# A fused attention and feed-forward layer on one core: the first chunk's transposes, the hand-over from attention to feed-forward, and the last store

**Trace summary.** The page is one execution under the profiler, slowest core; times in us unless marked ns, Lnnn a source line. Parts: engine busy times, 40 slices in busy tenths (PEclk is TensorE's granted clock), DMA queues, the critical chain, the costliest instruction groups (busy, mean ns, idle before and its releaser), DMA issues. The chain is left out here.

```text
span 1172.1 us, 19801 instructions
## 1 busy us (share of the span) xinstructions
PE 1116.0 (95%) x7290; PEld 635.0 (54%) x7290; DVE 905.6 (77%) x2276; ACT 714.9 (61%) x949; POOL 335.1 (29%) x425
## 2 busy tenths in 40 slices
PE   5999999999999999999999999999999799999998
PEld 4766644444444444444444444444443388888887
DVE  5688898998899899888899989889983055555553
ACT  4544377777767777786776777678677533222332
POOL 3865242142133213214213321421433311111100
PEclk9999999999999999999999999999999899999999
DMA  5898333034005105201500510342001011111101
GB/s 187 251 283 254 127 69 69 6 61 81 7 17 104 27 2 95 47 6 38 105 7 2 109 38 1 66 76 56 7 10 42 19 44 52 54 54 48 45 18 36
DMA packets 135776, 76.80 MB, mean 66 GB/s; under 512 B 91136, under 2 KB 114688, under 8 KB 135680
## 3 DMA queue, kind: packets, MB, share of 16 engines
q1 hardware_dynamic: 135680, 75.53, 26.0%
HBM read 45.62 MB, written 29.36 MB: 64 GB/s over the span
## 5 line engine op out<-in xcount | busy, mean ns | idle before, releaser
L817 ACT ACTIVATE probs<-score_ps 128x1024 f32<-128x1024 f32 (+3 forms) x640 | 537.2, 894 | 173.0 <-PE score_ps L911 167.7
L209 DVE TENSOR_REDUCE part_max<-ring 128x1 f32<-128x512 f32 x768 | 484.4, 684 | 46.0 <-PE ring L188 41.0
L188 PE MATMUL ring<-qk_sb 48*128 48x512 f32 (+3 forms) x1280 | 401.2, 431 | 18.8 <-DVE part_max L209 6.4
L188 PEld LDWEIGHTS ring<-qk_sb 48*128 48x128 f32 x1280 | 193.1, 184 | 308.5 <-DVE part_max L209 153.4
L931 PE MATMUL out_ps<-probs,v_sb 128*32 128x512 f32 (+3 forms) x2560 | 303.0, 546 | 0.0
L911 PE MATMUL score_ps<-qk_sb 50*128 50x512 f32 (+3 forms) x1280 | 252.0, 392 | 4.0 <-ACT probs L817 3.4
L206 DVE CUSTOM_DVE_ANT_0 unread<-ring,mask 128x384 bf16<-128x384 f32 (+3 forms) x512 | 225.8, 486 | 37.3 <-PE ring L188 36.4
L755 POOL TENSOR_SCALAR_AFFINE_SELECT probs<-probs 128x256 f32<-128x256 f32 x256 | 102.8, 408 | 374.9 <-ACT probs L817 372.1
L911 PEld LDWEIGHTS score_ps<-qk_sb 50*128 50x128 f32 x1280 | 140.3, 186 | 50.1 <-ACT probs L817 42.5
L733 POOL TENSOR_TENSOR inv_sum<-ctx_raw,minus_one 128x16 f32<-128x16 f32 x32 | 93.0, 2906 | 175.3 <-ACT ctx_raw L797 175.3
L1122 ACT ACTIVATE silu<-g_ps 128x512 f32<-128x512 f32 x48 | 28.7, 598 | 123.7 <-PE u_ps L1247 123.7
(11 more groups left out here) (121 smaller groups left out, 1106.4 us busy)
## 6 DMA issues: line engine op xcount, KB each, us to landing
qk_sb<-qk_scratch SPq DMA_DIRECT2D x384, 64.0 KB, 2.5
qk_scratch<-qk_sb SPq DMA_DIRECT2D x32, 512.0 KB, 5.4
xt<-in_L_attn_x SPq DMA_DIRECT2D x8, 512.0 KB, 5.9
v_scratch<-v_sb SPq DMA_DIRECT2D x8, 512.0 KB, 5.3
v_sb<-v_scratch SPq DMA_DIRECT2D x32, 128.0 KB, 3.6
ctx_scratch<-ctx_out SPq DMA_DIRECT2D x32, 128.0 KB, 2.0
xr<-in_L_attn_x SPq DMA_DIRECT2D x8, 512.0 KB, 5.1
ctx_now<-ctx_scratch SPq DMA_DIRECT2D x8, 512.0 KB, 4.1
```

What stands on the lines that cost most here:

```text
L188: mm = pe.matmul(bank[:, e * n:(e + 1) * n], ops.q(h, ROWS, slice(q_at, q_at + P)), ops.k(h, ROWS, slice(x * CH, x * CH + n)), start=(e == ...
L209: read = dve.tensor_reduce(to, bank[:, here], AX.X, ALU.max)
L817: act.activation(probs[:, n % PRING, :, lo:CH], score_ps[pair][:, :, lo:CH], ACT.Exp, scale=SCALE).then_inc(probs_done, 1)
```

**Starting point.**

| what | value |
|---|---|
| median of 3 runs | 1177.27 us (1175.45 to 1180.35) |
| profiled execution, its own time | 1174.09 us |
| its span in the profile | 1172.1 us |
| TensorE (PE) busy | 1116.0 us, 95% of the span |
| VectorE (DVE) busy | 905.6 us, 77% |
| ScalarE (ACT) busy | 714.9 us, 61% |
| GpSimd (POOL) busy | 335.1 us, 29% |
| TensorE busy from 0 to 15 us | 1.99 us |
| TensorE busy from 922.7 to 929.3 us | 0.73 us, granted clock 0.76 |
| TensorE busy from 929.3 to 934.0 us | 4.70 us, granted clock 0.61 |

**Computes.**

```python
def attn(x, W_exp, b_exp, W_comp, b_comp):
    q, k, v = split_heads(x @ W_exp + b_exp)          # each [B, 16, S, 16]
    scores = q @ k.T * rsqrt(16)
    scores = scores * mask - 1e10 * (1.0 - mask)      # causal
    ctx = softmax(scores) @ v
    return merge_heads(ctx) @ W_comp + b_comp

def ffn(x, w_gate, w_up, w_down):                     # weights times 1/127
    h = silu(x @ wg.T) * (x @ wu.T)
    return h @ wd.T

x = x + attn(layernorm(x), W_exp, b_exp, W_comp, b_comp)
x = x + ffn(layernorm(x), w_gate, w_up, w_down)
```

**Modification.** There are three edits, and a few names move into a class `Context` so that two blocks can use them.

1. Start. TensorE runs six matmuls (128x512) whose result nobody reads, once the fill of `unit0.qk` with ones is done. It then transposes the first chunk tile by tile, as each of the four tiles has been normalised. The first group of products is ordered by term instead of by half: two high x high products wait for the high parts, two with the low part of w for that, and only the last two for the low parts of x. GpSimd no longer waits for the biases ahead of the first two inverse deviations, and VectorE normalises chunk 1 after the low part of the first q tile instead of ahead of it.
2. Hand-over. The last context's transposes, its copy by ScalarE, its division on GpSimd and its store are done in the block of `feed`; `attend` ends with ScalarE's copy out of PSUM, behind which TensorE runs four matmuls whose result nobody reads. In `feed`, TensorE makes the transposes ahead of the first gate product, and GpSimd makes the division ahead of the bias addition for chunk 1.
3. End. The last chunk's 512 tokens are stored by two DMAs of 256 tokens, each after its half of the result.

```diff
--- before.py
+++ after.py
@@ -50,7 +50,7 @@
 WN = FH * D // P
 W_BANKS = WN // CH
 RING_FROM = 20
-BORDER_FILL, FIRST_FILL = 8, (5, 5)
+BORDER_FILL, END_FILL, FIRST_FILL, WARM_FILL = 8, 4, (5, 5), 6
 W_ROUND = (16, 32, 48)
 W_TURN = tuple(first + k for first in W_ROUND for k in (1, 2, 3, 6, 7, 8))
 HB = 3
@@ -401,9 +401,9 @@
             pool.wait_ge(v_ones, 1)
             pool.wait_ge(mask_made, 1)
             pool.wait_ge(exponent_set, 1)
-            pool.wait_ge(b_in, 32)
             for n in range(2):
                 inverse_deviation(n)
+            pool.wait_ge(b_in, 32)
             for n in range(NCH):
                 if n in (2, 4, 6):
                     weight_rest(n // 2 - 1)
@@ -508,13 +508,14 @@
                 xT_low(0, k)
             statistics(1)
             aggregate(1)
-            normalise(1)
             dve.wait_ge(mask_made, 1)
             for s, (n, kind, i) in enumerate(SLOTS_OF):
                 for event, k in ring_at.get(s, ()):
                     maxima.take(dve, 0, event, k)
                 if kind == "qk":
                     qk_low(n, i)
+                    if s == 0:
+                        normalise(1)
                 elif kind == "turn" and n + 1 < NCH:
                     xT_low(n + 1, i)
                     if i == 0 and n + 2 < NCH:
@@ -532,14 +533,36 @@
         @block.tensor
         def _(pe):
             def turn(n, k):
-                if n > 0:
-                    pe.wait_ge(xT_lo_done, n * KD + k)
+                pe.wait_ge(xT_lo_done, n * KD + k)
                 pe.wait_ge(normed, n * CT + CT)
                 for t in range(CT):
-                    mm = pe.transpose((v_ps if n == 0 and k == 1 else t_ps)[:, t * P:(t + 1) * P], xn[:, t, k * P:(k + 1) * P], consts.ident[:])
+                    mm = pe.transpose(t_ps[:, t * P:(t + 1) * P], xn[:, t, k * P:(k + 1) * P], consts.ident[:])
                 mm.then_inc(turned, 1)
 
+            def turn_first():
+
+                for t in range(CT):
+                    pe.wait_ge(normed, t + 1)
+                    for k in range(KD):
+                        mm = pe.transpose((v_ps if k else t_ps)[:, t * P:(t + 1) * P], xn[:, t, k * P:(k + 1) * P], consts.ident[:])
+                        if t == CT - 1:
+                            mm.then_inc(turned, 1)
+
             terms = [(w_hi, xT_hi), (w_lo, xT_hi), (w_hi, xT_lo)]
+
+            def project_first():
+
+                for j, (wx, xx) in enumerate(terms):
+                    if j == 0:
+                        pe.wait_ge(w_hi_done, 1)
+                        pe.wait_ge(xT_hi_done, KD)
+                    elif j == 1:
+                        pe.wait_ge(w_lo_done, 1)
+                    else:
+                        pe.wait_ge(xT_lo_done, KD)
+                    for k in range(KD):
+                        mm = pe.matmul(qk_ps[0][:], wx[:, k, 0:P], xx[:, 0, k, :], start=(j + k == 0), stop=(j + k == KD + 1))
+                mm.then_inc(qk_full, 1)
 
             def project_qk(n, m):
                 if m == 0:
@@ -574,12 +597,15 @@
                 mm.then_inc(wf_turned, 1)
 
             pe.wait_ge(ident_made, 1)
-            for k in range(KD):
-                turn(0, k)
-            pe.wait_ge(w_lo_done, 1)
+            pe.wait_ge(k_ones, 1)
+            for i in range(WARM_FILL):
+                pe.matmul(w_ps[:], unit0.qk[:, 1, 0, 0:P], unit0.qk[:, 1, 0, 0:CH], start=True, stop=True)
+            turn_first()
             loaded = set()
             for s, (n, kind, i) in enumerate(SLOTS_OF):
-                if kind == "qk":
+                if s == 0:
+                    project_first()
+                elif kind == "qk":
                     project_qk(n, i)
                 elif kind == "v":
                     project_v(n, i)
...
@@ -709,7 +727,6 @@
             for stored in qk_stored[0] + qk_stored[1] + v_stored:
                 sp.wait_ge(stored, NCH // 2 * 16 + FREE)
             all_steps(sp, step)
-            store_ctx(UG - 1, 1, QC - 1)
 
         @block.gpsimd
         def _(pool):
@@ -725,17 +742,8 @@
                 pool.wait_ge(v_ones, 1)
 
             def scale_ctx(u, c, start):
-
-                n = u * QC + c
                 emptied(pool, start)
-                if n > 0:
-                    pool.wait_ge(ctx_ready, n)
-                pool.tensor_tensor(inv_sum[:], ctx_raw[:, c % 2, :, HD], minus_one[:], ALU.pow).then_inc(inv_done, 1)
-                pool.wait_ge(inv_done, n + 1)
-                if n >= 2:
-                    pool.wait_ge(ctx_stored[c % 2], u * 32 + 16 * (c // 2))
-                pool.tensor_tensor(ctx_out[:, c % 2], ctx_raw[:, c % 2, :, 0:HD],
-                                   inv_sum[:, :, None].to_broadcast([P, CT * UH, HD]), ALU.mult).then_inc(ctx_ready, 1)
+                context.scale(pool, u, c)
 
             pool.memset(minus_one[:], -1.0).then_inc(minus_set, 1)
             pool.wait_ge(minus_set, 1)
@@ -772,7 +780,6 @@
                         pool.tensor_copy(front.x1_kept, front.x1).then_inc(x1_kept, 1)
 
             all_steps(pool, step)
-            scale_ctx(2 * UG - 1, QC - 1, ring_start(2 * UG - 1) + last_events)
             pool.wait_ge(x1_kept, 1)
 
         @block.scalar
@@ -824,7 +831,6 @@
 
             all_steps(act, step)
             copy_out(2 * UG - 1, QC - 1)
-            take(2 * UG - 1, ("ctx_rows", QC - 1), ring_start(2 * UG - 1) + last_events)
 
         @block.vector
         def _(dve):
@@ -971,7 +977,8 @@
             all_steps(pe, step)
             for a in range(LAG):
                 weigh(2 * UG - 1, 1, *ORDER[a - LAG])
-            fill(2 * UG - 1, 1, ("ctx_rows", QC - 1), ring_start(2 * UG - 1) + last_events)
+            for i in range(END_FILL):
+                pe.matmul(score_ps[0][:, 0, :], gu_hi[:, 0, i % KD, 0:P], gu_hi[:, 0, i % KD, 0:CH], start=True, stop=True)
 
 
 class Constants:
@@ -981,6 +988,38 @@
         self.ident = sbuf(nc, ctx, "ident", [P, P])
         self.mask = sbuf(nc, ctx, "mask", [P, CH])
         self.minus_half = sbuf(nc, ctx, "minus_half", [P, CT])
+
+
+class Context:
+
+
+    def __init__(self, nc, ctx):
+        self.turned_back = sbuf(nc, ctx, "ctxT", [P, 2, CH])
+        self.raw = sbuf(nc, ctx, "ctx_raw", [P, 2, CT * UH, VW])
+        self.inv_sum = sbuf(nc, ctx, "inv_sum", [P, CT * UH])
+        self.minus_one = sbuf(nc, ctx, "minus_one", [P, CT * UH])
+        self.out = sbuf(nc, ctx, "ctx_out", [P, 2, CT * UH, HD])
+        self.inv_done, self.ready, self.last_full, self.last_copied = [
+            ctx.enter_context(nc.semaphore(n)) for n in ("inv_done", "ctx_ready", "last_full", "last_copied")]
+        self.stored = [ctx.enter_context(nc.semaphore(f"ctx_stored{i}")) for i in range(2)]
+
+    def scale(self, pool, u, c):
+
+        n = u * QC + c
+        if n > 0:
+            pool.wait_ge(self.ready, n)
+        pool.tensor_tensor(self.inv_sum[:], self.raw[:, c % 2, :, HD], self.minus_one[:], ALU.pow).then_inc(self.inv_done, 1)
+        pool.wait_ge(self.inv_done, n + 1)
+        if n >= 2:
+            pool.wait_ge(self.stored[c % 2], u * 32 + 16 * (c // 2))
+        pool.tensor_tensor(self.out[:, c % 2], self.raw[:, c % 2, :, 0:HD],
+                           self.inv_sum[:, :, None].to_broadcast([P, CT * UH, HD]), ALU.mult).then_inc(self.ready, 1)
+
+    def store(self, sp, ctx_scratch, i, b, c):
+        sp.wait_ge(self.ready, (i * B + b) * QC + c + 1)
+        toks = slice(b * S + c * CH, b * S + (c + 1) * CH)
+        to = ctx_scratch[toks, bass.ds(i * (UH * HD), UH * HD)].rearrange("(t p) f -> p t f", p=P)
+        sp.dma_start(to, self.out[:, c % 2].rearrange("p (t h) d -> p t (h d)", h=UH)).then_inc(self.stored[c % 2], 16)
 
 
 class Front:
...
@@ -1071,18 +1110,22 @@
 
             sp.sem_inc(stored, FREE)
             for i in range(2):
-                sp.wait_ge(ctx_stored[i], 16 * sum(c % 2 == i for c in range(B * UG * QC - 1)))
+                sp.wait_ge(context.stored[i], 16 * sum(c % 2 == i for c in range(B * UG * QC - 1)))
+            context.store(sp, ctx_scratch, UG - 1, 1, QC - 1)
             for n in range(0, QC - 2):
                 load(n + 2)
                 store(n)
             for i in range(2):
-                sp.wait_ge(ctx_stored[i], B * UG * QC * 8)
+                sp.wait_ge(context.stored[i], B * UG * QC * 8)
             for n in range(QC - 2, NCH - 2):
                 load(n + 2)
                 store(n)
             store(NCH - 2)
-            store(NCH - 1)
-            sp.wait_ge(stored, NCH * 16 + FREE)
+            for i in range(2):
+                sp.wait_ge(res_done, (NCH - 1) * 2 + i + 1)
+                toks = out[bass.ds((NCH - 1) * CH + i * (CH // 2), CH // 2), :]
+                sp.dma_start(toks.rearrange("(t p) d -> p t d", p=P), res[:, 2 * i:2 * i + 2, :]).then_inc(stored, 16)
+            sp.wait_ge(stored, (NCH + 1) * 16 + FREE)
 
         @block.gpsimd
         def _(pool):
@@ -1101,6 +1144,8 @@
```

(27 more changed lines are left out.)

**Estimate beforehand.** TensorE was taken to bound nearly all of the kernel, busy for 95% of the span. Gains of 2.5 + 4.4 + 1.6 + 0.6 = 9.1 us, or 0.8%, gave 1168 us, range 1163.5 to 1172.5 us.

**Outcome.** Faster: a run takes 0.61% less time than it did.

| | before | after |
|---|---|---|
| median | 1178.63 us of 7 runs (1175.38 to 1180.35) | 1170.06 us of 7 runs (1166.53 to 1173.86) |
| ratio | 1 | 0.9939, 95% interval 0.9918 to 0.9960 |
| profiled execution, its span | 1172.1 us | 1172.0 us |
| its mean granted clock | 0.991 | 0.985 |

The change makes the kernel 0.61% faster, about 7.2 us (4.7 to 9.7 us by the interval), against 9.1 us forecast. The two medians lie 8.6 us apart; the 7.2 us are those of the ratio, and the means of the seven runs differ by as much. The two profiled executions have the same span all the same.

What follows compares the result with a forecast made beforehand.

Steps and rivals of the forecast that it cites:

- 2.5 us at the start: Start: three savings sum to 3 us, counted as 2.5 us because dense DMA traffic in mid-projection may eat a part.
- 6.0 us at the hand-over from attention to feed-forward: Between attention and feed: 4.4 us from TensorE starting sooner and 1.6 us from the first twelve products at full clock.
- 0.6 us at the last store: End: the last store needed 3.0 us to land; half of it should need about 0.6 us less.
- 4.4 us of idle time: Hand-over: block ends at about 923.3 us, TensorE starts at about 924.1 instead of 929.20 us; four transposes cost 0.7 us.
- 1.6 us of clock: First twelve gate and up products: 4.58 us becomes some 2.8 us if filling matmuls keep the clock up; 1.6 us gained.
- the division has slack in the feed: Feed: GpSimd's 3.6 us of division move beside TensorE and have slack.
- 1 us for the biases: Start: GpSimd's first step waited for the bias load until 8.59 us; without that, normalisation comes about 1 us earlier.
- 1.5 us for the order by term: First product group: four of six products can run while VectorE still makes the low parts, about 1.5 us.
- 0.5 us for the tile-wise transposes: Start: transposing the first chunk tile by tile saves about 0.5 us.
- The deduction for dense transfers: Mid-projection: dense DMA traffic may eat part of the start's 3 us, so 2.5 us was counted.

**Why the prediction was right in its direction and size, and where its steps missed.**

The prediction was 1168 us, 9.1 us faster, as the sum of 2.5 us at the start, 6.0 us at the hand-over from attention to feed-forward, and 0.6 us at the last store. Measured were 1170.06 us and a ratio of 0.9939 (0.9918 to 0.9960), 7.2 us.

**Main cause: TensorE no longer waits for the last context's division.** Before, attention's block could end only when the last context had been transposed, divided on GpSimd (2.90 us for the power, 0.62 us for the multiplication) and its store issued. TensorE idled 5.15 us ahead of the feed and then ran at 1.2 GHz for most of the first twelve products, 4.58 us. With the division moved into the feed's block, the stretch from the copy out of PSUM to the end of these products went from 11.10 to 4.60 us, 6.50 us fewer. With this edit alone it was 4.61 us, and that kernel's ratio to before was 0.9967 (0.9952 to 0.9982), 3.9 us. Over all traces the stretch took 11.0 to 11.1 us in the three with the old hand-over, and 4.6 us in the four with the new one and its fillers. The forecast of 4.4 us of idle time and 1.6 us of clock, 6.0 us, was sound: 4.8 us were won ahead of the first product and 1.7 us in the twelve products. So was that the division has slack in the feed: TensorE's waits there sum to 1.1 us before and after.

**That step named a wrong keeper of the clock.** The forecast made the 1.6 us hang on the four unread matmuls at the end of attention. Without them, in one trace and four timed runs, the granted clock was 1.00 all the same, the twelve products took 2.88 us, the hand-over was 0.44 us shorter than with them, and the whole kernel's ratio was 0.9942 against 0.9939. What is left as the keeper of the clock is the shorter idle time, 0.97 us where it was 5.15 us; before, the clock had fallen within that idle time (0.50 from 927 us on).

**The start brought about what was forecast, for a partly wrong reason.** 2.5 us were counted, of a sum of 3 us: 1 us for the biases, 1.5 us for the order by term, 0.5 us for the tile-wise transposes. The start's edit alone gave a ratio of 0.9985 (0.9971 to 0.9998), 1.8 us, and its trace reached attention 2.2 us sooner. The first scores of attention came at 132.9 to 136.5 us in the five traces with the start's edit and at 136.6 to 138.4 us in the three without, 134.7 against 137.7 us on average; so few traces, with such a spread, give no more than the order of the gain. The chain itself became shorter by less than the sum in the profiled pair: GpSimd's first step came 0.82 us sooner once it no longer waited for the biases, and the first tile was read 2.24 us sooner, which leaves 1.4 us for the other two terms together, against 2.0 us forecast. In the first group TensorE still waited 1.12 us for ScalarE's high parts.

The deduction for dense transfers had the wrong cause: in the trace without the fillers at the end of attention, nothing of 3.6 us was lost at a DMA share of 1.01 from 60 to 80 us. With the start's edit alone, and with the whole change, 0.7 to 0.9 us were lost there, and in both the granted clock was 0.91. The kernel with the hand-over's edit alone, whose start is the old one, lost 0.7 us there too, at the same clock. The six unread matmuls at the start have no gain that can be seen: without them the ratio was 0.9943 (0.9923 to 0.9964).

How much of the start is left in one execution hangs on when the clock rises. It first reached 2.4 GHz at 18.2, 19.7, 20.9 and 15.7 us without fillers, and at 18.5, 9.1, 10.4 and 17.2 us with them; in the trace with 9.1 us it was back at 1.2 GHz from 12.5 to 15.9 us. The Trainium skill, page "TensorE: Matmul & The Clock Gate", section "What's actually happening", says that what sets the clock runs free and isn't reset by a kernel's start, so that the transition moves with where the first matmul falls, by 500 ns either way. These traces agree that it moves from one execution to the next, but by far more: by 9.4 us among the four with fillers, whose instructions up to there are the same.

**The last store was worth what was forecast.** The forecast took 0.6 us off for half the bytes. Half of them landed in 2.1 us where the whole took 3.0 us, so halving did not halve the time, and from the last issue to the end 2.57 us passed instead of 3.33 us, about 0.8 us fewer. No timed run has this edit alone, and 0.8 us is less than what the timed runs resolve.

**What the forecast left out: tiles that moved in SBUF.** To be shared by two blocks, the context's tiles are allocated earlier, and all tiles behind them stand 8320 bytes further on. Most groups of twelve gate and up products then take 2.79 us instead of 2.72 us, and from the first to the last such group 225.47 us pass instead of 224.21 us. The kernel before with nothing but these places changed took 2.79 us for a group and 225.26 us for the feed; the changed kernel with 1920 unused bytes more, which makes the distance 10240 bytes, took 2.72 us and 223.97 us. The three other traces with the 8320 bytes had 224.7 us, so the cost is 0.5 to 1.3 us. This is a good part of the missing 1.9 us (9.1 less 7.2), though the interval of 2.5 us to either side would hold the whole forecast too.

**Sum of the parts.** Start 1.8, hand-over 6.5, end 0.8, feed -0.5 to -1.3: 7.8 to 8.6 us, within the measured 4.7 to 9.7 us. With the timed 3.9 us for the hand-over, which hold the feed's loss already, the sum is 6.5 us, and the measured 7.2 us lie between the two. What stays open is that the hand-over alone was timed at 3.9 us (up to 5.7 by its interval), where its trace says 5.2 to 6.0 us with the feed's loss taken off.

**What to carry to other kernels.**

Where blocks follow each other and all engines must finish the first, look at what stands last in it: a small division on a slow engine cost 6.5 us here, because TensorE idled through it and then ran at half clock, and it cost nothing once it ran beside the next block's first products. Take fillers out again and time the kernel before keeping them; once the long idle time was gone, the ones at this border were worth nothing, or lost 0.4 us. When an edit moves an allocation, compare the pace of untouched groups between the traces, and don't read a small change from one pair of spans: these two were 0.1 us apart where the timed runs differ by 7.2 us.

**What the runs showed of the hardware.**

- The pace of matmuls depended on where tiles stand in SBUF: 2.72 or 2.79 us for the same twelve products of 512 columns at a granted clock of 1.00, with the instructions unchanged, and 2.72 us again when all tiles stood another 1920 bytes on. Which operand it is stays open.
- In the midst of dense work the granted clock fell for a few microseconds, and executions fell behind in steps there, by 0.7 to 0.9 us in the projection and mostly by 1.4 to 1.9 us in attention. In the profiled kernel after, the clock was 0.57 from 66 to 70 us, with TensorE busy for all of those 4 us:

```profile
66.00:70.00 4.00, 4.00 (x17) 3.20 (x16) 2.03 (x11) 0.60 (x1) 3.96 (x4) 0.57 1.01 328
```

- Among runs of one kernel a lower mean clock goes with a longer span: of the changed kernel, 1164.5 us at 0.993 and 1170.4 us at 0.984. What sets the number of falls was not tried.
